# A recommender tower on one core: next-tile look-ups placed among the second half's turned rows

## The chip, the cores and the metric

One core of one Trainium2 chip runs the kernel. The metric is the device time of one execution in microseconds (us); lower is better. TensorE (PE) multiplies, VectorE (DVE) and ScalarE (ACT) copy and convert, GpSimd (POOL) issues gathers, and SyncE (SP) issues most other transfers.

## What is computed

For each of 2048 samples, 26 table rows of 128 numbers are looked up. They and the sample's dense features (27 vectors in all) are multiplied pair by pair, and the products go through three dense layers.

```python
e = jnp.stack([tbl_0[ids[:, 0]], ..., tbl_25[ids[:, 25]]], axis=1)   # 2048 x 26 x 128
sd = jnp.einsum('bfd,bd->bf', e, dense)
ss = jnp.einsum('bfd,bgd->bfg', e, e)
pairs = ss[:, iu, ju]                                                 # f < g
z = jnp.concatenate([dense, sd, pairs], axis=1)
h = jnp.concatenate([z, dense], axis=1)
h = jnp.maximum(h @ W_top1 + b_top1, 0.0)                             # 607 -> 512
h = jnp.maximum(h @ W_top2 + b_top2, 0.0)                             # 512 -> 256
y = h @ W_top3                                                        # 256 -> 1
```

## The kernel before

The samples go in 8 tiles (t = 0 to 7) of 256, each of two halves (u = 0, 1) of 128. All of a tile's 27 vectors must stand in `vectors`, with the feature dimension on the partitions, before its products.

- **Look-ups.** Ten small tables stay in SBUF. VectorE makes one-hot rows out of the ids (`make_onehot`, four units per pair of tables, in a ring of four), and TensorE multiplies tables by them: `look_up(t, pair)` is 32 matmuls (L509, L511) into one PSUM bank. From tile 2 on, ScalarE makes the fourth unit of pairs 1 to 4. Tile 1's pairs 0 and 1 are looked up early, in tile 0.
- **Gathers.** The other 16 tables' rows come by indirect DMAs of GpSimd (L464), 16 per half, in four groups g of four. `turn(t, u, [g])` transposes one group into a PSUM bank (L523). GpSimd may refill a half's rows once the blocks of the tile before, up to that half's last turned one, are done.
- **Copies out.** `block_out` copies a block out of its bank into `vectors`: look-ups and even groups by ScalarE (L756), odd groups by VectorE (L978). The four banks `ps_v` go round in the order of `number_of`.
- **Products.** `multiply(t, k, part)`, k = 0 to 3, is 64 small matmuls (L540). k = 0, 1 need the first half, k = 2, 3 the second. `gram_out` copies them out (ScalarE for even k, VectorE L985 for odd).
- **Regroup.** SP sends the tile's products to HBM and reads them back in another layout in nine transfers, in time for the next tile's layers. In the last tile each half goes by itself (`half_out`, `half_back`).
- **Layers.** While tile t's vectors are collected, `layer1(t-1, m)` (m = 0 to 3, 12 matmuls each, L555 to L572), `layer2(t-1, m)` (two, 12 matmuls each) and `layer3` run for the tile before. `layer1(t-1, 0)` waits for `x_split` (VectorE's `split_x`, L995) ahead of its first matmul, then for `pairs_hi` and `pairs_lo`. In the last tile `half_layer1` to `half_layer3` do both halves, after everything else.

Each engine's order is written out by hand. On TensorE, a middle tile is: look_up 0, layer3 of t-2, turn (0, g=0), look_up 1, turn, look_up 2, turn, look_up 3, turn, look_up 4; layer1 and multiply of the first half in turns; turn (1, g=0, 1), multiply, turn (1, g=2, 3), layer1 m=3; then multiply of the second half among layer2. VectorE and ScalarE follow the same order in their own queues, and each waits in it.

Of the kernel before, what the change touches and what calls it, by code (L numbers as in the profile page):

```python
# [82 lines left out]
def turned_block(u, g):  # L83
# [6 lines left out]
IN_LATER_TILES = ([0, turned_block(0, 0), 1, turned_block(0, 1), 2, turned_block(0, 2), 3, turned_block(0, 3), 4]  # L90
                  + [turned_block(1, g) for g in range(GB)])
# [10 lines left out]

def number_of(t, b):

    if t == 0:
        return IN_FIRST_TILE.index(b)
    before = t * BLOCKS - (len(EARLY) if t > 1 else 0)
    return before + [c for c in IN_LATER_TILES if (t, c) not in EARLY].index(b)

# [6 lines left out]
def half_done(t, u):  # L116

    return max(number_of(t, turned_block(u, GB - 1)), number_of(t, LB - 1))

# [28 lines left out]
def build_dlrm_tower(nc, ids, looked_ids, dense, tables, small_tables, w1_pairs, w1_dense, b1, w2, b2, w3, eye,  # L148
# [3 lines left out]
    with ctx:  # L152
# [225 lines left out]
        def _(sp):  # L378
# [56 lines left out]
            half_back(sp, 0, range(len(ROWS)))  # L435
            half_out(sp, 1)
            half_back(sp, 1, LAST_BY_SP)
            store(tiles - 2)
# [31 lines left out]
        def _(pe):  # L470
# [14 lines left out]
            def look_up(t, pair):  # L485

                if t == 0:
                    pe.wait_ge(lo_made, 2 * pair + 2)
                early = (t, pair) in EARLY
                if early:  # L490
                    if pair == 0:
                        pe.wait_ge(spread_out, LB)
                    sums, done = ps_h[pair], early_summed
                else:
                    number = number_of(t, pair)
                    bank_free(number)
                    sums, done = ps_v[number % V_BANKS], turned[number % V_BANKS]
                for n in range(UNITS):
                    unit = unit_number(t, pair) * UNITS + n
                    if by_act(t, pair, n):  # L500
                        pe.wait_ge(act_onehot_made, act_units(t, pair, n))
                    else:
                        pe.wait_ge(onehot_made, dve_units(t, pair, n))
                    for c in range(UC):
                        for h in range(2):
                            l, chunk = 2 * pair + h, n * UC + c
                            to = sums[:, h * TILE:(h + 1) * TILE]
                            a = onehot[:, unit % RING, c, h, :]
                            nc.tensor.matmul(to, table_hi[:, l, chunk, :], a, start=chunk == 0 and h == 0, stop=False,  # L509
                                             skip_group_check=True)  # L510
                            last = nc.tensor.matmul(to, table_lo[:, l, chunk, :], a, start=False,  # L511
                                                    stop=chunk == CHUNKS - 1, skip_group_check=True)
                    if n < UNITS - 1:
                        last.then_inc(onehot_used, 1)
                last.then_inc(done, 1)
# [11 lines left out]
            def multiply(t, k, part):  # L527
                if k % (BATCHES // SUBS) == 0 and part == 0:
                    pe.wait_ge(x_put, t + 1)
                    for bank in range(V_BANKS):  # L530
                        pe.wait_ge(vectors_out[bank], uses_to(bank, half_done(t, k * SUBS // BATCHES)))
                    if t == 1:
                        pe.wait_ge(early_out, len(EARLY))
# [121 lines left out]
            for t in range(1, tiles):  # L655
                if t >= 2:
                    look_up(t, 0)
                    layer3(t - 2)
                turn(t, 0, [0])
                if t >= 2:  # L660
                    look_up(t, 1)
                turn(t, 0, [1])
                look_up(t, 2)
                turn(t, 0, [2])
                look_up(t, 3)
                turn(t, 0, [3])
                look_up(t, 4)
# [8 lines left out]
                multiply(t, 1, 0)  # L676
                if t == tiles - 1:
                    break
                turn(t, 1, range(0, GB // 2))
                multiply(t, 1, 1)  # L680
                turn(t, 1, range(GB // 2, GB))
                layer1(t - 1, 3)
# [59 lines left out]
        def _(act):  # L742
# [67 lines left out]
            def half_layer_out(u, step):  # L810
# [3 lines left out]
                if step < M1:  # L814
                    bias = b1_sb[:, step:step + 1]
                    if (u, step) == (0, 0):
                        act.wait_ge(products, tiles * BATCHES)
# [68 lines left out]
            for t in range(1, tiles):  # L886
                if t >= 2:
                    make_onehot(t, 1)
                    block_out(t, 0)
                    layer_out(t - 2, M1 + M2)  # L890
                block_out(t, turned_block(0, 0))
                if t >= 2:
                    make_onehot(t, 2)
                    block_out(t, 1)
# [7 lines left out]
                block_out(t, turned_block(0, 2))  # L902
                if t >= 2:
                    make_onehot(t, 4)
                block_out(t, 3)
                round_x(t - 1)
# [7 lines left out]
                block_out(t, turned_block(1, 2))  # L914
                layer_out(t - 1, 3)
                if t == tiles - 1:
                    break
                layer_out(t - 1, M1)
# [4 lines left out]
            layer_out(t - 1, M1)  # L923
            layer_out(t - 1, M1 + 1)
            half_back(act, 1, LAST_BY_ACT)
            half_layer_out(0, 0)
            layer_out(t - 1, M1 + M2)
            for step in range(1, M1):
                half_layer_out(0, step)
            for m in range(M2):  # L930
# [7 lines left out]
        def _(dve):  # L938
# [147 lines left out]
            for t in range(1, tiles):  # L1086
                put_x(t)
                if t >= 2:
                    make_onehots(t, 1)
                    make_onehots(t, 2)  # L1090
                block_out(t, turned_block(0, 1))
# [3 lines left out]
                make_onehots(t, 3)  # L1095
                make_onehots(t, 4)
# [3 lines left out]
                for m in range(M1 - 1):  # L1100
# [13 lines left out]
            t = tiles - 1  # L1114
            dve.wait_ge(last_weights_in, 32)
            nc.vector.tensor_tensor(last_wd[:, 0:UPPER1], last_wd[:, 0:UPPER1], last_wd[:, UPPER1:], ALU.add
                                    ).then_inc(last_summed, 1)
            gram_out(t, 1)
            block_out(t, turned_block(1, 1))
            block_out(t, turned_block(1, 3))  # L1120
            split_r1(t - 1, M1 - 1)
            gram_out(t, 3)
            for m in range(M2):
                weigh(t - 1, m)
            for u in range(SUBS):
# [66 lines left out]
```

## Time and profile before

| | us |
|---|---|
| median of 3 runs | 376.37 |
| lowest and highest | 376.01, 378.49 |
| the profiled execution | 377.07 |
| its span | 375.2 |

The profile tells of one execution. Its span is from the first to the last instruction. "Busy" is the time in which an engine executes; the chain of waits and the timeline tell what ended an idle stretch. A matmul's end is modelled, and two matmuls in a row overlap, so distances between starts are the better measure. PEclk 1.00 is TensorE's clock at 2.4 GHz, 0.50 at 1.2 GHz.

### The profile page before, as it was taken

Reading aid. Unit: us, or ns where it says so; the run is one execution under the profiler, and the core shown is the slowest. Engines: PE = TensorE matmul, PEld = TensorE weight load, DVE = VectorE, ACT = ScalarE, POOL = GpSimd, SP = SyncE. Lnnn points to the kernel's source line nnn. Section 1 sums busy time; section 2 is a strip of 40 time slices with the busy share of each in tenths; the row PEclk is TensorE's granted clock in tenths of the full one; section 3 lists DMA queues with packets and bytes.
Section 4 is the critical chain, followed back from the end, with each engine's and each line's share of the span. In section 5 each row is a group of like instructions: output and inputs, shape, how many; then the busy total and the mean of one; then the engine's idle time right before and its main releaser. Section 6 shows DMA issues by size and latency. Waiting matters only on the chain.

```text
span 375.2 us, 14110 instructions
## 1 busy us (share of the span) xinstructions
PE 337.3 (90%) x6260; PEld 314.0 (84%) x6260; DVE 196.8 (52%) x416; ACT 181.1 (48%) x305; POOL 265.1 (71%) x260
## 2 busy tenths in 40 slices
PE   1888678799999979999999979999999979998886
PEld 1788677787899969998999869998999969997875
DVE  3799473765276444755276434655366435653110
ACT  6786201424248621784248531784358521784132
POOL 5777777887777777777777777777777777776000
PEclk9989959999999989999999989999999989999899
DMA  7667497572255324642365414643365324642210
GB/s 253 190 214 225 83 162 191 155 180 70 86 163 153 96 57 129 163 128 75 85 171 147 101 53 121 169 124 82 87 174 148 93 52 140 156 162 73 72 50 0
DMA packets 35240, 47.23 MB, mean 126 GB/s; under 512 B 9562, under 2 KB 25324, under 8 KB 35180
## 3 DMA queue, kind: packets, MB, share of 16 engines
q1 hardware_dynamic: 23953, 28.95, 26.0%
q0 software_dynamic: 8192, 16.79, 18.4%
q8 instruction: 49, 0.80, 0.9%
q10 hardware_dynamic: 3035, 0.59, 0.9%
q14 instruction: 11, 0.09, 0.1%
HBM read 39.23 MB, written 7.74 MB: 125 GB/s over the span
## 4 chain that ended last, share of the span: by engine, by line
PE 40%; POOL 33%; issue 12%; DMA 6%; ACT 5%; DVE 3%; POOLq 0%; SPq 0%; ACTq 0%; DVEq 0%
POOL rows L464 33%; PE ps_v L509 8%; PE ps_v L511 8%; PE ps_g L540 5%; DMA rows<-in_tbl,idx 4%; PE ps_h L555 4%; PE ps_v L523 3%; PE ps_h L556 3%; ACT table_hi L828 2%; DVE onehot L963 2%; DMA staging<-in_looked_ids 1%; PE ps_h L613 1%; PE ps_h L509 1%; PE ps_h L511 1%; PE ps_h L588 1%
## 5 line engine op out<-in xcount | busy, mean ns | idle before, releaser
L464 POOL DMA_INDIRECT rows<-in_tbl,idx x256 | 264.9, 1035 | 80.2 <-issue 75.9
L509 PE MATMUL ps_v<-onehot,table_hi 128*128 128x256 f32 x608 | 150.2, 288 | 3.8 <-DVE onehot L963 3.8
L511 PE MATMUL ps_v<-onehot,table_lo 128*128 128x256 f32 x608 | 146.8, 283 | 0.0
L509 PEld LDWEIGHTS ps_v<-onehot,table_hi 128*128 128x128 f32 x608 | 116.6, 192 | 5.3 <-DVE table_lo L1045 2.8
L511 PEld LDWEIGHTS ps_v<-onehot,table_lo 128*128 128x128 f32 x608 | 116.8, 192 | 0.0
L963 DVE TENSOR_SCALAR onehot<-spread,rown_sb 128x512 fp32r<-128x512 int32 x184 | 81.9, 503 | 22.3 <-PE ps_v L511 14.9
L756 ACT COPY vectors<-ps_v 128x512 f32<-128x512 f32 x70 | 43.9, 642 | 44.9 <-PE ps_v L523 29.4
L540 PE MATMUL ps_g<-vectors 128*32 128x27 f32 x4096 | 57.0, 200 | 8.1 <-issue 6.9
L540 PEld LDWEIGHTS ps_g<-vectors 128*32 128x32 f32 x4096 | 48.4, 116 | 18.8 <-issue 11.4
L523 PE MATMUL ps_v<-eye_sb,rows 128*128 128x128 f32 x256 | 38.7, 282 | 10.8 <-DMA rows<-in_tbl,idx 9.5
L963 DVE TENSOR_SCALAR onehot<-staging,rown_sb 128x512 fp32r<-128x512 int32 x80 | 35.5, 501 | 13.1 <-PE ps_v L511 8.0
L523 PEld LDWEIGHTS ps_v<-eye_sb,rows 128*128 128x128 f32 x256 | 28.5, 142 | 15.8 <-DMA rows<-in_tbl,idx 11.0
L801 ACT ACTIVATE work<-ps_h,b_sb 128x256 f32<-128x256 f32 x28 | 13.3, 476 | 50.0 <-PE ps_h L572 50.0
L1006 DVE TENSOR_TENSOR r_lo<-work,r_hi 128x256 fp32r<-128x256 f32 x28 | 11.9, 426 | 47.6 <-ACT r_hi L802 39.7
L768 ACT ACTIVATE onehot<-spread,rown_sb 128x512 fp32r<-128x512 int32 x32 | 21.4, 716 | 28.0 <-PE ps_v L511 28.0
L978 DVE COPY vectors<-ps_v 128x512 f32<-128x512 f32 x32 | 22.1, 690 | 22.8 <-PE ps_v L523 22.8
L772 ACT ACTIVATE onehot<-onehot,ones 128x1024 fp32r<-128x1024 f32 x24 | 27.7, 1154 | 0.8
L556 PE MATMUL ps_h<-pairs_hi,w_lo 128*128 128x256 f32 x84 | 22.6, 295 | 0.0
L555 PE MATMUL ps_h<-pairs_hi,w_hi 128*128 128x256 f32 x84 | 22.4, 292 | 0.0
L805 ACT ACTIVATE work<-ps_h,b_sb 128x256 f32<-128x256 f32 x14 | 6.7, 476 | 25.1 <-PE ps_h L588 25.1
L555 PE MATMUL ps_h<-r_hi,w_hi 128*128 128x256 f32 x56 | 18.4, 328 | 0.0
L768 ACT ACTIVATE onehot<-staging,rown_sb 128x512 fp32r<-128x512 int32 x16 | 10.7, 716 | 14.1 <-PE ps_v L511 14.1
(78 smaller groups left out, 365.7 us busy)
## 6 DMA issues: line engine op xcount, KB each, us to landing
grams_out<-work SPq DMA_DIRECT2D x7, 864.0 KB, 4.5
spread<-ids_copies SPq DMA_DIRECT2D x20, 256.0 KB
rows<-in_tbl,idx POOLq DMA_INDIRECT x256
staging<-in_small_tables SPq DMA_DIRECT2D x5, 512.0 KB, 5.2
staging<-ids_copies SPq DMA_DIRECT2D x10, 256.0 KB
work<-in_small_tables SPq DMA_DIRECT2D x3, 512.0 KB
rows<-in_small_tables SPq DMA_DIRECT2D x2, 512.0 KB, 4.3
half_grams_out<-work SPq DMA_DIRECT2D x2, 432.0 KB, 2.6
```

What stands on the lines that cost most here:

```text
L464: nc.gpsimd.indirect_dma_start(rows[u][:, v, :], None, tables[f], bass.IndirectOffsetOnAxis(ap=idx[:, t, u, f:f + 1], axis=0),).then_inc(r ...
L509: nc.tensor.matmul(to, table_hi[:, l, chunk, :], a, start=chunk == 0 and h == 0, stop=False, skip_group_check=True)
L511: last = nc.tensor.matmul(to, table_lo[:, l, chunk, :], a, start=False, stop=chunk == CHUNKS - 1, skip_group_check=True)
L523: last = nc.tensor.transpose(ps_v[number % V_BANKS][:, n * P:(n + 1) * P], rows[u][:, v, :], eye_sb[:])
L540: last = nc.tensor.matmul(ps_g[k % GRAM_BANKS][c * COLUMNS:(c + 1) * COLUMNS, q, 0:VECTORS], vectors[:, first:first + 2 * COLUMNS - 1:2], ...
L555: nc.tensor.matmul(to, w_hi, a_hi, start=first, stop=False)
L556: nc.tensor.matmul(to, w_lo, a_hi, start=False, stop=False)
L756: nc.scalar.copy(to, frm).then_inc(vectors_out[bank], 1)
L768: last = nc.scalar.activation(to[:, c], spread_place(now), ACT.Abs, bias=rown_sb[:, chunk:chunk + 1], scale=-1.0)
L772: nc.scalar.activation(to, to.bitcast(F32), ACT.Relu, bias=ones[:, 0:1], scale=-1.0).then_inc(act_onehot_made, 1)
L963: last = nc.vector.tensor_scalar(onehot[:, unit % RING, c, :, :], spread_place(unit_number(t, pair)), rown_sb[:, chunk:chunk + 1], None, A ...
L978: nc.vector.tensor_copy(to, frm).then_inc(vectors_out[bank], 1)
```

## The change

The list of blocks is one sequence over all tiles. Look-ups 0 and 1 of tile t+1 stand among the turned blocks of tile t's second half. The last quarter of look-up 1 is done after the last products. Layer 1's fourth part goes up between the first turned blocks of the second half. In the first half, turned block g stands behind look-up g+1, where it stood ahead of it. The copies of the two look-ups wait for the tile's last products. In the last tile, layers 2 and 3 of tile 6 go among the turned blocks, and two parts of the first half's layer 1 among the second half's products. ScalarE and VectorE follow. SP stores tile 6's result before it sends the second half's products.

```diff
-IN_LATER_TILES = ([0, turned_block(0, 0), 1, turned_block(0, 1), 2, turned_block(0, 2), 3, turned_block(0, 3), 4]
-                  + [turned_block(1, g) for g in range(GB)])
+IN_LATER_TILES = [turned_block(0, 0), 2, turned_block(0, 1), 3, turned_block(0, 2), 4, turned_block(0, 3)]
...
+def sequence(tiles):
+
+    blocks = [(0, b) for b in IN_FIRST_TILE]
+    for t in range(1, tiles):
+        last = [(t, turned_block(1, g)) for g in range(GB)]
+        if t < tiles - 1:
+            last = last[0:2] + [(t + 1, 0), last[2], (t + 1, 1), last[3]]
+        blocks += [(t, b) for b in IN_LATER_TILES] + last
+    return blocks
...
+def own_uses(bank, t, number):
+
+    own = [n for n in range(number + 1) if n % V_BANKS == bank and SEQUENCE[n][0] <= t]
+    return uses_to(bank, own[-1])
...
@@ sync
             half_back(sp, 0, range(len(ROWS)))
+            store(tiles - 2)
             half_out(sp, 1)
             half_back(sp, 1, LAST_BY_SP)
-            store(tiles - 2)
...
@@ tensor
             for t in range(1, tiles):
-                if t >= 2:
-                    look_up(t, 0)
-                    layer3(t - 2)
                 turn(t, 0, [0])
                 if t >= 2:
-                    look_up(t, 1)
-                turn(t, 0, [1])
-                look_up(t, 2)
-                turn(t, 0, [2])
-                look_up(t, 3)
-                turn(t, 0, [3])
-                look_up(t, 4)
+                    layer3(t - 2)
+                for g in range(1, GB):
+                    look_up(t, g + 1)
+                    turn(t, 0, [g])
...
                 multiply(t, 1, 0)
+                turn(t, 1, [0])
+                layer1(t - 1, 3)
+                multiply(t, 1, 1)
+                turn(t, 1, [1])
                 if t == tiles - 1:
                     break
-                turn(t, 1, range(0, GB // 2))
-                multiply(t, 1, 1)
-                turn(t, 1, range(GB // 2, GB))
-                layer1(t - 1, 3)
+
+                look_up(t + 1, 0)
+                turn(t, 1, [2])
+                look_up(t + 1, 1, range(0, UNITS - 1))
+                turn(t, 1, [3])
                 multiply(t, 2, 0)
...
                 multiply(t, 3, 1)
+                look_up(t + 1, 1, [UNITS - 1])
...
             t = tiles - 1
-            multiply(t, 1, 1)
-            turn(t, 1, range(GB))
+            layer2(t - 1, 0)
+            turn(t, 1, [2])
+            layer2(t - 1, 1)
+            turn(t, 1, [3])
+            layer3(t - 1)
             multiply(t, 2, 0)
-            layer1(t - 1, 3)
+            half_layer1(0, 0)
             multiply(t, 2, 1)
+            half_layer1(0, 1)
             multiply(t, 3, 0)
             multiply(t, 3, 1)
-            for m in range(M2):
-                layer2(t - 1, m)
-            half_layer1(0, 0)
-            layer3(t - 1)
-            for m in range(1, M1):
+            for m in range(2, M1):
                 half_layer1(0, m)
...
@@ scalar, block_out
+                    if t >= 2 and b == 0:
+
+                        act.wait_ge(products, t * BATCHES)
...
@@ vector
                 make_onehots(t, 3)
+                block_out(t, turned_block(0, 1))
                 make_onehots(t, 4)
                 block_out(t, turned_block(0, 3))
                 split_x(t - 1)
                 split_pairs(t - 1)
...
+                gram_out(t, 1)
                 block_out(t, turned_block(1, 1))
-                gram_out(t, 1)
+                make_onehots(t + 1, 1)
                 block_out(t, turned_block(1, 3))
-                split_r1(t - 1, M1 - 1)
-                make_onehot(t + 1, 0, UNITS - 1)
+                make_onehots(t + 1, 2)
                 weigh(t - 1, 0)
                 weigh(t - 1, 1)
                 gram_out(t, 3)
```

## Rows read from the trace of the kernel before

**Rows 1.** The page: busy time, share of the span and instructions of each engine.
```profile
PE 337.3 (90%) x6260; PEld 314.0 (84%) x6260; DVE 196.8 (52%) x416; ACT 181.1 (48%) x305; POOL 265.1 (71%) x260
```

**Rows 2.** Gathers' line; stretch: length; busy of PE, PEld, DVE, ACT, POOL; clock, DMA.
```profile
L464 POOL DMA_INDIRECT rows<-in_tbl,idx x256: 940/945/2072, 2.9 to 344.4; - x128
...
113.40:155.65 42.25, 40.09 (x770) 37.30 (x769) 21.30 (x46) 20.52 (x35) 32.48 (x32) 0.96 0.41 111
```

**Rows 3.** Timeline of TensorE: start, us, line, operation, idle before and its releaser.
```profile
93.94 0.66 PE L523 MATMUL ps_v<-eye_sb,rows 128*128 128x128 f32 x4 [1.05 <-DMA rows<-in_tbl,idx]
...
102.89 0.39 PE L509 MATMUL ps_v<-onehot,table_hi 128*128 128x256 f32 x1
...
136.05 0.66 PE L523 MATMUL ps_v<-eye_sb,rows 128*128 128x128 f32 x4 [2.12 <-DMA rows<-in_tbl,idx]
...
146.38 0.38 PE L509 MATMUL ps_v<-onehot,table_hi 128*128 128x256 f32 x1
...
231.31 0.39 PE L509 MATMUL ps_v<-onehot,table_hi 128*128 128x256 f32 x1
...
271.19 0.38 PE L509 MATMUL ps_v<-onehot,table_hi 128*128 128x256 f32 x1
```

**Rows 4.** Stretches of 2 us (columns as in rows 2): TensorE behind, and in, a wait.
```profile
138.00:140.00 2.00, 2.00 (x69) 1.72 (x69) 0.53 (x2) 0.84 (x2) 1.39 (x3) 0.50 0.15 37
...
66.00:68.00 2.00, 0.53 (x53) 0.53 (x53) 1.91 (x5) 0.00 (x0) 1.70 (x2) 1.00 0.19 51
```

**Rows 5.** Timeline of TensorE: pieces of a tile, by their starts.
```profile
83.12 0.28 PE L555 MATMUL ps_h<-x_hi,wd_hi 128*128 128x256 f32 x1
...
90.29 1.09 PE L523 MATMUL ps_v<-eye_sb,rows 128*128 128x128 f32 x8
91.31 0.73 PE L540 MATMUL ps_g<-vectors 128*32 128x27 f32 x58
...
94.35 0.36 PE L555 MATMUL ps_h<-x_hi,wd_hi 128*128 128x256 f32 x1
...
95.95 0.97 PE L540 MATMUL ps_g<-vectors 128*32 128x27 f32 x64
...
284.06 0.60 PE L523 MATMUL ps_v<-eye_sb,rows 128*128 128x128 f32 x4
284.41 0.36 PE L509 MATMUL ps_v<-onehot,table_hi 128*128 128x256 f32 x1
...
288.24 0.60 PE L523 MATMUL ps_v<-eye_sb,rows 128*128 128x128 f32 x4
```

**Rows 6.** Timeline of VectorE: the copy of a turned block and split_x behind it.
```profile
81.42 0.68 DVE L978 COPY vectors<-ps_v 128x512 f32<-128x512 f32 x1
82.02 0.41 DVE L995 TENSOR_TENSOR x_lo<-x,x_hi 128x256 fp32r<-128x256 f32 x1
```

**Rows 7.** Timeline of TensorE: the last turned block, products directly behind it.
```profile
347.22 0.66 PE L523 MATMUL ps_v<-eye_sb,rows 128*128 128x128 f32 x4 [0.99 <-DMA rows<-in_tbl,idx]
348.82 0.93 PE L540 MATMUL ps_g<-vectors 128*32 128x27 f32 x64 [0.94 <-issue]
```

**Rows 8.** The tail: timelines of VectorE and TensorE, and stretches (DMA share, GB/s last).
```profile
344.88 0.61 DVE L985 COPY work<-ps_g 128x432 f32<-128x432 f32 x1
...
353.50:354.00 0.50, 0.50 (x77) 0.50 (x69) 0.43 (x1) 0.40 (x1) 0.00 (x0) 1.00 0.00 0
...
354.49 0.61 DVE L985 COPY work<-ps_g 128x432 f32<-128x432 f32 x1 [0.54 <-PE ps_g L540]
...
361.00:361.50 0.50, 0.50 (x7) 0.50 (x6) 0.00 (x0) 0.09 (x1) 0.00 (x0) 1.00 0.05 5
...
365.78 0.83 PE L613 MATMUL ps_h<-work,staging 128*128 128x128 f32 x6
```

**Rows 9.** Timelines of VectorE and ScalarE: tile 0's last products, its pairs rounded.
```profile
68.19 0.61 DVE L985 COPY work<-ps_g 128x432 f32<-128x432 f32 x1 [0.29 <-PE ps_g L540]
...
80.58 0.84 ACT L788 CAST pairs_hi<-work 128x768 fp32r<-128x768 f32 x1 [1.61 <-DMA work<-grams_out]
```

More of the change, by code:

```diff
@@ L100 @@
 EARLY = [(1, 0), (1, 1)]
+def sequence(tiles):
[6 more added lines that the diff above has]
+    return blocks
+SEQUENCE = sequence(8)
 def number_of(t, b):
[L105 to L108, printed above, removed]
+    return SEQUENCE.index((t, b))
 def uses_to(bank, number):
@@ L483, in spread_ids, with look_up @@
                 last.then_inc(ids_spread, 1)
-            def look_up(t, pair):
+            def look_up(t, pair, some=range(UNITS)):
                 if t == 0:
@@ L495, in look_up @@
                     number = number_of(t, pair)
-                    bank_free(number)
+                    if some[0] == 0:
+                        bank_free(number)
                     sums, done = ps_v[number % V_BANKS], turned[number % V_BANKS]
-                for n in range(UNITS):
+                for n in some:
                     unit = unit_number(t, pair) * UNITS + n
@@ L512, in look_up @@
                                                     stop=chunk == CHUNKS - 1, skip_group_check=True)
-                    if n < UNITS - 1:
-                        last.then_inc(onehot_used, 1)
-                last.then_inc(done, 1)
+                    last.then_inc(onehot_used if n < UNITS - 1 else done, 1)
             def turn(t, u, some):
@@ L530, in multiply @@
                     for bank in range(V_BANKS):
-                        pe.wait_ge(vectors_out[bank], uses_to(bank, half_done(t, k * SUBS // BATCHES)))
+                        pe.wait_ge(vectors_out[bank], own_uses(bank, t, half_done(t, k * SUBS // BATCHES)))
                     if t == 1:
@@ L816, in half_layer_out @@
                     if (u, step) == (0, 0):
-                        act.wait_ge(products, tiles * BATCHES)
+                        act.wait_ge(products, (tiles - 1) * BATCHES + BATCHES // SUBS)
                     last = nc.scalar.activation(last_r1[:, u, step, :], frm, ACT.Relu, bias=bias)
@@ L887, in _ @@
                 if t >= 2:
-                    make_onehot(t, 1)
                     block_out(t, 0)
-                    layer_out(t - 2, M1 + M2)
+                    make_onehot(t, 2)
+                    block_out(t, 1)
                 block_out(t, turned_block(0, 0))
                 if t >= 2:
-                    make_onehot(t, 2)
-                    block_out(t, 1)
+                    layer_out(t - 2, M1 + M2)
                 if t == 1:
@@ L901, in _ @@
                 block_out(t, 2)
-                block_out(t, turned_block(0, 2))
                 if t >= 2:
@@ L905, in _ @@
                 block_out(t, 3)
+                block_out(t, turned_block(0, 2))
                 round_x(t - 1)
@@ L913, in _ @@
                 block_out(t, turned_block(1, 0))
-                block_out(t, turned_block(1, 2))
                 layer_out(t - 1, 3)
@@ L917, in _ @@
                     break
+                make_onehot(t + 1, 1)
+                block_out(t, turned_block(1, 2))
                 layer_out(t - 1, M1)
@@ L921, in _ @@
             t = tiles - 1
-            gram_out(t, 2)
[L923 to L927, printed above, removed]
+            layer_out(t - 1, M1)
+            block_out(t, turned_block(1, 2))
+            layer_out(t - 1, M1 + 1)
+            layer_out(t - 1, M1 + M2)
+            half_layer_out(0, 0)
+            gram_out(t, 2)
             for step in range(1, M1):
                 half_layer_out(0, step)
+            half_back(act, 1, LAST_BY_ACT)
             for m in range(M2):
@@ L1087, in _ @@
                 put_x(t)
[L1088 to L1091, printed above, removed]
                 if t == 1:
@@ L1099, in _ @@
                 split_pairs(t - 1)
-                for m in range(M1 - 1):
+                for m in range(M1):
                     split_r1(t - 1, m)
@@ L1114, in _ @@
             t = tiles - 1
+            gram_out(t, 1)
+            block_out(t, turned_block(1, 1))
             dve.wait_ge(last_weights_in, 32)
@@ L1117, in _ @@
                                     ).then_inc(last_summed, 1)
[L1118 to L1122, printed above, removed]
             for m in range(M2):
                 weigh(t - 1, m)
+            block_out(t, turned_block(1, 3))
+            gram_out(t, 3)
             for u in range(SUBS):
```

## The prediction

> **What bounds the kernel now.** I read the page's engine shares first. TensorE is busy for 90% of the span [rows 1], so no look at shares alone can say that it is free to take work elsewhere. Then GpSimd: it issues 256 gathers, the first at 2.9 us and the last at 344.4 us [rows 2], one per 1.34 us, and in the steady part 32 of them (one tile) fill 42.25 us, of which they are busy 32.48 [rows 2]. The rest is 0.3 us between any two, so GpSimd waits for nobody, and the table rows arrive at a pace that nothing this change touches can better: one tile per 42.2 us, the last of them at 347.2 us [rows 7]. Third, TensorE tile by tile in the timeline. From one first look-up to the next it takes 39.88 us where it waited for nothing (231.31 to 271.19 [rows 3]) and 43.49 us where it waited 2.12 us for rows (102.89 to 146.38 [rows 3]). In that second kind of tile the granted clock fell to its lower level behind the wait [rows 4]: from the wait's end to the next look-up 10.33 us passed (136.05 to 146.38) against 8.95 us (93.94 to 102.89 [rows 3]), so the fall cost 1.4 us. 43.49 - 2.12 - 1.4 = 40.0: the work of a tile is the same. So rows pace the kernel at about 42.2 us, TensorE needs 40.0 us, and the 2.2 us between them is all that better filling of the wait can be worth in each tile. It is worth that only if nothing new stops TensorE for longer than 2.2 us a tile.
>
> **What the change moves.** In tile t = 1 to 6 two look-ups of tile t+1 (32 and 24 matmuls, at 3.83 us for 32 [rows 5]) and layer1(t-1, 3) go ahead of the last turned block, turn(t,1,[3]), whose rows land last. This removes the waits for rows: TensorE would reach that block about 8 us later than before, and the rows are there. It adds nothing in matmuls. But I count three places where TensorE now stands directly behind VectorE or ScalarE.
>
> A: turn(t,0,[3]) went from ahead of look_up(t,4) to behind it, directly ahead of layer1(t-1,0). VectorE's queue has block_out of that block, then split_x, and layer1 waits for split_x before its first matmul. From the start of the turn: 0.66 us for the four transposes [rows 7], 0.60 us until x_lo may start behind the copy, 0.41 us for x_lo (81.42, 82.02 [rows 6]), and 0.2 us until TensorE runs (as from the copy's end to 348.82 [rows 7]) make 1.87 us. Unhindered, a layer begins 0.41 us after the turn's start (93.94 to 94.35 [rows 5]). A costs 1.46 us per tile. In the kernel before, the copy and split_x had a whole look-up as cover. ScalarE's x_hi and pairs_hi come in time: they follow its one-hot for look_up(t,4) as before.
>
> B: multiply(t,2,0) now stands directly behind turn(t,1,[3]); before, layer1(t-1,3) stood between and hid the copy out of PSUM. The last tile of the trace shows the bare form: turn at 347.22, products at 348.82 [rows 7], 1.60 us. Before it was 0.41 + 1.60 us with the layer (93.94, 94.35, 95.95 [rows 5]); after it is 1.60 us here and the layer's 1.60 us elsewhere, so B costs 1.2 us.
>
> C: the copy of look_up(t+1,0) must wait for the tile's last product, because `vectors` is a single buffer, and turn(t+1,0,[0]) uses its bank. ScalarE's copy takes about as long as the quarter look-up kept back for that (0.96 us, a quarter of 3.83). I take 0.2 us; bounds 0 and 0.6 us.
>
> Given back: four blocks that stood in pairs (1.02 us a pair, 90.29 to 91.31 [rows 5]) now stand alone ahead of a layer or a look-up at 0.35 to 0.41 us [rows 5], about 0.4 us less.
>
> New tile by difference: 39.9 + 1.46 + 1.2 + 0.2 - 0.4 = 42.4 us; laid end to end from the same rows I get 42.2. I take **42.3 us**, bounds 41.0 (each transfer between engines shorter by 0.4 us) and 43.3. So TensorE's new tile is as long as the rows' pace: the waits for rows (1.05 and 2.12 us in tiles 1 and 2 [rows 3], and their like later) and the falls of the clock go, and waits for VectorE of the same size come.
>
> **The sum.** Tile 1 is anchored at layer1(0,0), 83.12 us before [rows 5]; with A it is 84.99. To its second-half turns 7.17 us (83.12 to 90.29) as before: 92.16. That stretch is three times a layer of 1.60 and a batch of 64 products, which is 0.79 each. Then turn, layer1, multiply, turn, look-up, turn, three quarters of a look-up: 0.41 + 1.60 + 0.79 + 0.35 + 3.83 + 0.35 + 2.87 = 10.2: 102.4 at turn(1,1,[3]). To the mark behind multiply(1,3,1): before 8.95 us with the layer, now 8.95 - 2.01 + 1.60 = 8.54: mark 1 is at 111.0. Five tiles of 42.3: mark 6 at 322.5. In tile 7 the copy of the first half's last products (gram_out(7,1) on VectorE) comes 26.4 us later (42.3 less 15.9 us: turn, look-up, turn, three quarters, 8.54): 348.9, against 344.88 before [rows 8]. It is late by 4.0 us and 1.60 us of that is the layer moved ahead of it.
>
> The tail is then a chain through HBM, since the layers that covered it are gone. First half: from the copy to the regrouped data 8.6 us (344.88 until the DMA engines fell silent at about 353.5 [rows 8]). TensorE has two parts of layer2 (12 matmuls each, as a layer1 part 1.6 us), two blocks, layer3 and one product batch in that time, about 7 us with the waits between, and then waits. Then come the rest of half_layer1 (six matmuls, 0.83 us with the modelled end [rows 8], 0.7 without), products 0.8, half_layer1 0.9, products 1.6 us = 4.0, and 0.1 until VectorE copies. Second half: from its copy to the regrouped data 6.75 us (354.49 to about 361.2 [rows 8]); 0.1; and from the first of half_layer1(1,0)'s products on regrouped data to the end as before, 375.2 - 365.78 = 9.4 us [rows 8]. Sum 8.6 + 4.1 + 6.75 + 0.1 + 9.4 = 29.0. End of the span: 348.9 + 29.0 = 377.9 us, against 375.2: 2.7 us more. The profiled execution was itself 377.07 us, its span 375.2, and the median of the three runs 376.37. I add the difference to the median: **379.1 us**.
>
> GpSimd stays out of the way, narrowly: gathers for the second half of tile 2 begin at about 113.5 us [rows 2] and now also need look_up(2,1) done (its bank is counted in), at 111.0 + 0.9. Of the same sort is the regroup through HBM: in tile 0 it took from 68.19 to 80.58 us, 12.4 us [rows 9], and layer1 now wants it about 16 us after the mark, where five look-ups of 3.83 us and more stood between (over 20 us): some 2 us of room once ScalarE has rounded it.
>
> **The rivals.**
> 1. Rows go on being the bound (chance 0.20). If A, B and C together come to less than about 1.7 us a tile, TensorE catches up with the rows and reaches turn(7,1,[3]) at 347.2. It would have to be 6 us earlier than I have it, 1 us a tile. Then products at 348.82, 5.1 us to the last copy (353.9), and 6.75 + 0.1 + 9.4: 370.2 us, 5.0 less: **371.4 us**, faster. For it: VectorE has idle time in the second half. Against it: the 1.60 us is measured, and A is a dependency in queue order.
> 2. Half of the loss (0.15): tiles of 41.5 us end 4 us earlier, 375 us, no change.
> 3. The clock falls at the new gaps (0.08). Rows speak for both: it fell behind a wait of 2.12 us (0.50 [rows 4]) and not in 66 to 68 us, with TensorE busy for 0.53 us of 2 [rows 4]. A at 1.46 us is shorter than either. If it fell once a tile: 6 x 1.2 us, 386 us, slower. The Trainium skill ("TensorE: Matmul & The Clock Gate", HAM oscillation) tells of a loop whose every tile waits and restarts on the halved clock, paying half of the throttled time each tile; by that the kernel before already paid in some tiles, which the trace bears out with 1.4 us, and the new gaps would renew it.
> 4. Regrouped data comes late (0.07): with the next ids' broadcast right behind the grams on SP's queue it needs over 14.5 us; 1 us a tile is 6 us, 385 us.
>
> **How the numbers follow.** A run can be told from no change at about 1%: 372.6 to 380.1 us. The forecast has 0.50, its own range 376 to 382.5, of which 0.17 lies above 380.1. Faster 0.20 (rival 1); slower 0.17 + 0.08 + 0.07 = 0.32; within 1% 0.33 + 0.15 = 0.48. The range of 371 to 383.5 takes in rivals 1 and 2 and leaves out 3 and 4.
>
> **What would show it.** Right: no waits of TensorE for rows after tile 2; a gap of about 1.4 us ahead of each layer1(t-1,0), ended by x_lo, and of 1 us ahead of multiply(t,2,0); marks 42.3 us apart; the lower clock gone between 120 and 345 us; a wait of TensorE for regrouped half data in the tail. Wrong: waits for rows still there in tiles 5 to 7, which means that the new waits are smaller than I priced them, and an end near 370.

## The result and the profile after

| | before | changed | ratio, 95% interval |
|---|---|---|---|
| first comparison, median | 376.19 us | 385.98 us | 1.0234 [1.0144, 1.0324] |
| again, beside 19 runs of before | 375.46 us | 385.07 us | 1.0278 [1.0223, 1.0333] |

The change makes the kernel 2.3 to 2.8% slower; the second interval lies above 2% as a whole. Here and below, medians are of all executions, and a ratio leaves out those over 1.5% above the fastest of their kernel and is taken to the kernel before as measured beside that run (medians of 374.5 to 375.6 us). The forecast was 379.1 us, its range ended at 383.5: the sign of the likeliest case was right, the size was not.

Two executions of the changed kernel were profiled. The first was the slowest of its five (span 388.7 us) and began late; the rows below are from the second, `after_again` (span 380.9 us), unless they say otherwise. In both kernels the execution's time is its span plus 1.87 us. The page of the second, engine shares and the granted clock in 40 slices:

```profile
span 380.9 us, 14116 instructions
...
PE 333.3 (87%) x6260; PEld 309.7 (81%) x6260; DVE 190.1 (50%) x416; ACT 180.4 (47%) x305; POOL 265.5 (70%) x260
...
PEclk9999979899999999999999999999999999999898
```

Against [rows 1], TensorE has the same matmuls and 4 us less busy time (the clock hardly falls between 60 and 350 us), in a span that is 5.7 us longer. Who waits for whom (engine, line, releaser: us in total, times, longest):

```profile
PE ps_g L555 <- issue: 8.8, 9, 2.4
PE ps_h L570 <- DVE x_lo L1016: 8.5, 7, 1.2
PE ps_g L555 <- DVE vectors L999: 4.1, 4, 1.2
...
PEld ps_h L628 <- DMA work<-half_grams_out: 4.0, 2, 3.0
...
PE ps_h L628 <- DMA work<-half_grams_out: 3.6, 2, 2.8
```

No wait for rows is left, where the kernel before had one in most tiles [rows 3]. In their place stand the two waits behind VectorE that the prediction calls A and B, and two for the regrouped halves. The line with "issue" holds idle time ahead of products with no releaser in the profile. Three of B's six waits (0.94, 0.83 and 0.94 us) are in it, so B is three waits of 0.98 to 1.18 us by the one line and three by the other; the fourth in the line of `vectors` is in tile 0. Most of the rest are stops in tile 0, to which the experiments come back. The timeline of TensorE around A and B (start, us, line, operation, idle before and its releaser), and the marks:

```profile
108.52 0.38 PE L526 MATMUL ps_v<-onehot,table_hi 128*128 128x256 f32 x1
...
123.30 0.60 PE L538 MATMUL ps_v<-eye_sb,rows 128*128 128x128 f32 x4
...
125.11 0.36 PE L570 MATMUL ps_h<-x_hi,wd_hi 128*128 128x256 f32 x1 [1.21 <-DVE x_lo L1016]
...
142.51 0.60 PE L538 MATMUL ps_v<-eye_sb,rows 128*128 128x128 f32 x4
...
144.21 0.97 PE L555 MATMUL ps_g<-vectors 128*32 128x27 f32 x64 [1.09 <-DVE vectors L999]
...
320.70 0.39 PE L526 MATMUL ps_v<-onehot,table_hi 128*128 128x256 f32 x1
```

A: from the turn to the layer 1.81 us, where [rows 5] have 0.41. B: from the turn to the products 1.70 us, where [rows 7] have 1.60. The first and last rows are marks 1 and 6, the quarter look-up behind a tile's last products: 212.2 us for five tiles, 42.4 each. The timeline of VectorE shows what stands in A:

```profile
123.94 0.69 DVE L999 COPY vectors<-ps_v 128x512 f32<-128x512 f32 x1 [4.34 <-PE ps_v L538]
124.55 0.41 DVE L1016 TENSOR_TENSOR x_lo<-x,x_hi 128x256 fp32r<-128x256 f32 x1
```

and that of ScalarE when the other operand of split_x was made:

```profile
122.86 0.40 ACT L803 CAST x_hi<-x 128x256 fp32r<-128x256 f32 x1
```

VectorE was idle for 4.34 us before this copy. In the last 0.7 us of them, from 123.26 us on, x_hi was there and split_x (0.41 us) could have been done, but its queue put it behind a block that TensorE had yet to turn. The tail, VectorE's and TensorE's timelines, which answer to [rows 8]:

```profile
347.50 0.60 DVE L1006 COPY work<-ps_g 128x432 f32<-128x432 f32 x1
...
356.73 0.60 PE L628 MATMUL ps_h<-work,staging 128*128 128x128 f32 x2 [2.85 <-DMA work<-half_grams_out]
...
362.58 0.61 DVE L1006 COPY work<-ps_g 128x432 f32<-128x432 f32 x1 [10.10 <-PE ps_g L555]
...
370.00 0.90 PE L628 MATMUL ps_h<-work,staging 128*128 128x128 f32 x5 [0.80 <-DMA work<-half_grams_out]
```

and stretches of it (length; busy of PE, PEld, DVE, ACT, POOL; clock, DMA share, GB/s):

```profile
354.00:356.50 2.50, 0.00 (x0) 0.00 (x0) 0.00 (x0) 0.00 (x0) 0.00 (x0) 1.00 0.18 43
356.70:362.50 5.80, 5.58 (x207) 5.04 (x207) 0.00 (x0) 1.25 (x3) 0.00 (x0) 0.71 0.01 3
...
370.00:373.80 3.80, 3.46 (x16) 2.73 (x17) 0.00 (x0) 0.62 (x2) 0.00 (x0) 0.58 0.00 0
```

From 354.0 to 356.5 us no engine works: a few hundred packets under 512 bytes, on their way back, are nearly all that moves. Behind each of the two waits the clock is low. From the first copy to the end of the span 33.4 us pass, where I had 29.0.

### The profile page after: what moved, and what is told of

The parts are those of the page before. It is cut to its first block, busy times and chain, and to the rows that moved or that the text cites. A ratio compares the mean times of both kernels' runs of the same rounds, so it can differ in the third digit from the quotient of the medians.

```text
span 388.7 us, 14116 instructions
## 1 busy us (share of the span) xinstructions
PE 337.8 (87%) x6260; PEld 313.6 (81%) x6260; DVE 189.8 (49%) x416; ACT 180.3 (46%) x305; POOL 266.0 (68%) x260
## 4 chain that ended last, share of the span: by engine, by line
PE 72%; DMA 9%; DVE 6%; SPq 5%; ACT 4%; issue 3%; ACTq 0%; DVEq 0%
PE ps_v L526 17%; PE ps_v L528 16%; PE ps_g L555 11%; PE ps_h L570 7%; PE ps_v L538 6%; DMA spread<-in_looked_ids 5%; PE ps_h L571 5%; PE ps_h L587 3%; DVE onehot L984 2%; PE ps_h L628 2%; DVE vectors L999 2%; SPq L426 2%; ACT table_hi L848 2%; PE ps_h L603 1%; SPq L428 1%
## 5 line engine op out<-in xcount | busy, mean ns | idle before, releaser
L526 PE MATMUL ps_v<-onehot,table_hi 128*128 128x256 f32 x608 | 153.3, 292 | 4.4 <-DVE onehot L984 4.4
L528 PE MATMUL ps_v<-onehot,table_lo 128*128 128x256 f32 x608 | 149.1, 285 | 0.7 <-issue 0.7
L526 PEld LDWEIGHTS ps_v<-onehot,table_hi 128*128 128x128 f32 x608 | 118.2, 194 | 9.1 <-issue 7.1
L528 PEld LDWEIGHTS ps_v<-onehot,table_lo 128*128 128x128 f32 x608 | 118.4, 195 | 0.0
L984 DVE TENSOR_SCALAR onehot<-spread,rown_sb 128x512 fp32r<-128x512 int32 x184 | 78.8, 490 | 24.3 <-PE ps_v L528 9.9
L984 DVE TENSOR_SCALAR onehot<-staging,rown_sb 128x512 fp32r<-128x512 int32 x80 | 34.4, 492 | 12.2 <-DMA staging<-in_looked_ids 5.5
L570 PE MATMUL ps_h<-pairs_hi,w_hi 128*128 128x256 f32 x84 | 21.3, 282 | 0.0
L571 PE MATMUL ps_h<-pairs_hi,w_lo 128*128 128x256 f32 x84 | 21.3, 281 | 0.0
L570 PE MATMUL ps_h<-x_hi,wd_hi 128*128 128x256 f32 x28 | 10.5, 373 | 8.5 <-DVE x_lo L1016 8.5
```

The lines of the kernel that those rows point to most:

```text
L570: nc.tensor.matmul(to, w_hi, a_hi, start=first, stop=False)
L571: nc.tensor.matmul(to, w_lo, a_hi, start=False, stop=False)
L984: last = nc.vector.tensor_scalar(onehot[:, unit % RING, c, :, :], spread_place(unit_number(t, pair)), rown_sb[:, chunk:chunk + 1], None, A ...
```

## The experiments

The theory after the result: tiles are paced by A and B (tile theory), and the tail by the way through HBM and by the clock. The rivals were that the loss sits in one of the two places only, or in a late start.

### Each wait undone: turn_back, layer_back, both_back

The changed kernel again, as the one to compare with:

> The changed kernel as it is, once more, since its one profile had a start that was 3 us later than that of the kernel before (a broadcast of ids in tile 0 landed later) and a clock at 0.50 in its last 25 us. If both are chance of that execution, its span is 381 to 384 us, look-up marks stay 42.0 us apart, and mark 1 lies near 111 us. If they belong to the change, mark 1 is again near 114 us and the clock falls in the tail again. Tile theory (waits behind VectorE pace the tiles): no waits for rows. Tail theory: the waits for the regrouped halves and the low clock are there again.

It measured 385.07 us. Its mark 1 was at 108.5 us, in the first execution at 114.3. The chain of waits of the first execution has half of the reason, and the same step of the second beneath it (start, us, what):

```profile
56.43 11.53 DMA spread<-in_looked_ids
```
```profile
56.31 8.66 DMA spread<-in_looked_ids
```

A broadcast of ids in tile 0 landed 2.9 us later, long before anything the change touches. A stop among tile 0's products was 1.6 us longer (3.70 us against 2.08); the last 1.2 us are not accounted for. The kernel is the same in both executions, so the late start does not belong to the change; the waits in the tiles and the low clock in the tail were there again.

turn_back undoes A:

```diff
-IN_LATER_TILES = [turned_block(0, 0), 2, turned_block(0, 1), 3, turned_block(0, 2), 4, turned_block(0, 3)]
+IN_LATER_TILES = [turned_block(0, 0), 2, turned_block(0, 1), 3, turned_block(0, 2), turned_block(0, 3), 4]
...
-                for g in range(1, GB):
-                    look_up(t, g + 1)
-                    turn(t, 0, [g])
+                look_up(t, 2)
+                turn(t, 0, [1])
+                look_up(t, 3)
+                turn(t, 0, [2, 3])
+                look_up(t, 4)
```

> One part undone: the first half's last turned block stands ahead of look_up(t,4) again, so that its copy and split_x have a look-up as cover. Tile theory: the 1.2 us wait ahead of layer1(t-1,0) is gone in all seven tiles and marks come 40.7 us apart instead of 42.0; by tile 6 TensorE is 7 us ahead and near the rows, total 6 to 8 us below the changed kernel (about 377 us). Tail theory (the loss sits behind the last products, tiles are paced by rows anyway): less than 2 us.

378.04 us, ratio to before 1.0065 [1.0031, 1.01]: 7.0 us below the changed kernel, within the 6 to 8 expected. No wait for x_lo is left. Tiles came to 41.6 us rather than 40.7, 0.9 us less than in after_again, where A was priced at 1.4 us by the starts. Two stops of 0.7 us with no semaphore behind them stand in one of the five tiles; such stops are in after_again too, so they do not explain the difference, and it stays open.

layer_back undoes B (ScalarE's and VectorE's queues follow):

```diff
                 turn(t, 1, [0])
-                layer1(t - 1, 3)
+                if t == tiles - 1:
+                    layer1(t - 1, 3)
                 multiply(t, 1, 1)
...
                 turn(t, 1, [3])
+                layer1(t - 1, 3)
                 multiply(t, 2, 0)
```

> The other part undone alone: layer1(t-1,3) stands between the last turned block and the second half's products again, in tiles 1 to 6. Tile theory: the 1.0 us wait ahead of multiply(t,2,0) is gone, marks 41.0 us apart, total 4 to 6 us below the changed kernel (about 379 us). Tail theory: less than 2 us.

381.02 us, 1.0176 [1.0113, 1.0238]: 4.0 us below the changed kernel, tiles of about 41.2 us, at the lower edge of what was expected.

> Both parts undone. Tile theory: TensorE needs 39.9 us per tile, less than the rows' 42.2, so the waits for rows come back in tiles 5 to 7 and rows pace the end: last turned block at 347 to 349 us, total 9 to 12 us below the changed kernel (373 to 376 us), little or nothing below the kernel before if the tail is as long as in the changed kernel. Tail theory: same total as the changed kernel within 2 us.

377.09 us, 1.0049 [1.0014, 1.0083]: 8.0 us below, not the 11 that the two give one by one. Rows set the pace again. Among the waits of both_back is:

```profile
PE ps_v L538 <- DMA rows<-in_tbl,idx: 7.1, 6, 1.9
```

Six waits for rows, the last ahead of turn(7,1,[3]) at 346.9 us. Of some 9.6 us that the change costs, undoing the two waits gives back 8. With both gone, what is left of the change is still 0.5% above the kernel before. That number holds the new last tile as well, so it does not price the early look-ups alone.

### The last tile: last_only, tail, all3

last_only is the kernel before with the changed last tile (the TensorE part of the diff; the other engines follow):

```diff
             t = tiles - 1
+            turn(t, 1, [0])
+            layer1(t - 1, 3)
             multiply(t, 1, 1)
-            turn(t, 1, range(GB))
+            turn(t, 1, [1])
+            layer2(t - 1, 0)
+            turn(t, 1, [2])
+            layer2(t - 1, 1)
+            turn(t, 1, [3])
+            layer3(t - 1)
             multiply(t, 2, 0)
-            layer1(t - 1, 3)
+            half_layer1(0, 0)
             multiply(t, 2, 1)
+            half_layer1(0, 1)
             multiply(t, 3, 0)
             multiply(t, 3, 1)
-            for m in range(M2):
-                layer2(t - 1, m)
-            half_layer1(0, 0)
-            layer3(t - 1)
-            for m in range(1, M1):
+            for m in range(2, M1):
                 half_layer1(0, m)
```

> The kernel before with the last tile's order of the change alone (tiles 1 to 6 as before). If the change's new tail is itself a loss: layers 2 and 3 stand ahead of the last turned block, which comes 4 to 5 us later than 347 us since TensorE had only 1 us to spare there, the waits for the regrouped halves appear, and the total is 1 to 4 us above the kernel before. If the tail's order is a gain that the look-ups then lose: 2 to 4 us below it.

379.01 us, 1.0094 [1.0062, 1.0126]: the new last tile is a loss by itself, of 2.3 to 4.7 us. Its stretches of 3.5 us with the wait for regrouped data, and of the products and half layers behind it:

```profile
349.00:352.50 3.50, 0.92 (x59) 0.69 (x45) 0.00 (x0) 0.07 (x1) 0.00 (x0) 0.95 0.22 49
352.50:359.00 6.50, 6.46 (x207) 5.90 (x207) 0.00 (x0) 1.25 (x3) 0.00 (x0) 0.50 0.01 3
```

In the kernel before, layers of tile 6 stood where TensorE now has nothing, and the second half's last products were done at 354.5 [rows 8]; here they are done at 359.1.

tail is the changed kernel with one thing undone, the first half's layer 1 among the products (and ScalarE's gram_out(7,2) ahead of it):

```diff
             multiply(t, 2, 0)
-            half_layer1(0, 0)
             multiply(t, 2, 1)
-            half_layer1(0, 1)
             multiply(t, 3, 0)
             multiply(t, 3, 1)
-            for m in range(2, M1):
+            for m in range(M1):
                 half_layer1(0, m)
```

> The changed kernel, but all four parts of the first half's layer 1 stand behind the second half's products, as in the kernel before. Transfer theory (TensorE waits 2.85 us for the regrouped first half while the second half's products stand behind it, so that the second half's way through HBM starts late): the four batches of products follow the last turn in a row, the second half's data is regrouped 7 us behind them, about 6 us earlier than in the changed kernel, and the end comes 5 to 7 us earlier (about 379 us). Rival (the wait only changes its place, since the first half's layers still need the regrouped data): 0 to 2 us.

382.56 us, 1.0208 [1.0152, 1.0264]: 2.5 us below the changed kernel, half of what the transfer theory wanted, and with an interval that overlaps the changed kernel's [1.0223, 1.0333]. The products did not run in a row: TensorE stopped for 2.31 and 2.11 us among them. all3 puts the three edits together:

> Both blocks undone as in both_back, and the tail's order undone as in tail. Transfer theory: last turned block at 347 us as the rows set it, products in a row until 352, regrouped at 359, 9.4 us more: span 368 to 369, total about 370 us, 1 to 2% below the kernel before. Rival: like both_back, 377 us.

375.13 us, 0.9992 [0.9953, 1.003]: as the kernel before, and 5 us above what I expected. Its products in the tail, TensorE's timeline:

```profile
346.92 1.25 PE L555 MATMUL ps_g<-vectors 128*32 128x27 f32 x121 [0.42 <-issue]
350.58 1.36 PE L555 MATMUL ps_g<-vectors 128*32 128x27 f32 x128 [2.41 <-issue]
354.31 0.33 PE L555 MATMUL ps_g<-vectors 128*32 128x27 f32 x7 [2.37 <-issue]
```

256 products, and two stops of 2.4 us in the middle of batches, where no instruction waits for a semaphore. Together they are as long as the 5 us that are missing; that they make all of it is not shown.

### The stops among the products: all3_shift, before_shift

Between the two stops lie exactly 128 products, which are 256 instructions with their weight loads. If a stop follows the place in the instruction stream, instructions added far ahead of it must move it. 26 small matmuls (52 instructions) were added at 6 us, where TensorE was idle for 4.4 us:

```diff
                 spread_ids(pair)
+                if pair == 1:
+                    for _ in range(26):
+                        nc.tensor.matmul(ps_v[3][:, 0:64], pick[:, 0:1].to_broadcast([NL, P]), ids_row[:, 0:64],
+                                         start=True, stop=True)
```

> all3 with the same 26 small matmuls at 6 us. Position theory: the stops among the second half's products, after 121, 128 and before the last 7 in both kernels that have the products in a row, come 26 products earlier: after about 95 and again after 128 more. Rival (a stop is a wait for a semaphore or a buffer of the work itself): they stay after 121 and 249. Total within 2 us of all3.

TensorE's timeline:

```profile
349.22 3.20 PE L555 MATMUL ps_g<-vectors 128*32 128x27 f32 x223 [0.41 <-issue]
353.72 0.49 PE L555 MATMUL ps_g<-vectors 128*32 128x27 f32 x33 [1.30 <-issue]
```

The stop after 249 products is now after 223, 26 earlier, as the position theory says. The one expected after 95 was not there. Tile 0 shows the same twice more. In its second half all the kernels here without the 26 matmuls stop after 203 products with 53 to go, and both kernels with them after 177, with 79 to go (all3, then all3_shift):

```profile
61.05 2.99 PE L555 MATMUL ps_g<-vectors 128*32 128x27 f32 x203 [0.83 <-DVE vectors L1001]
66.45 0.96 PE L555 MATMUL ps_g<-vectors 128*32 128x27 f32 x53 [2.41 <-issue]
```
```profile
66.56 2.60 PE L555 MATMUL ps_g<-vectors 128*32 128x27 f32 x177 [0.83 <-DVE vectors L1005]
70.18 1.06 PE L555 MATMUL ps_g<-vectors 128*32 128x27 f32 x79 [1.02 <-issue]
```

In its first half the stop after 159 products (44.8 us in all3) came after 133. The total was 373.82 us, 0.996 [0.9914, 1.0007], the lowest of all kernels here, but not clear of the kernel before.

> The kernel before with 26 small matmuls (52 instructions with their weight loads, read by nobody) in TensorE's idle 4.4 us at 6 us: the same number of added instructions as in before_late, and no late start. Position theory (TensorE's instructions come in blocks of a fixed size, and where a block ends among dense products it stops): the stop of 2.2 us seen in before_late among the last tile's products is here too, and the total is 2 to 4 us above the kernel before, so that before_late's late start of 3 us cost nothing by itself. Rival (before_late lost its time to the late start): no stop there, total as before within 1 us.

```profile
347.14 0.72 PE L540 MATMUL ps_g<-vectors 128*32 128x27 f32 x58
348.86 1.35 PE L540 MATMUL ps_g<-vectors 128*32 128x27 f32 x128 [1.00 <-issue]
352.87 0.26 PE L540 MATMUL ps_g<-vectors 128*32 128x27 f32 x6 [2.65 <-issue]
```

The kernel before, with nothing changed but 52 instructions whose result is read by nobody, has two stops 128 products apart in its last tile, and costs 377.9 us, 1.0067 [1.0036, 1.0098]. That the stops go by the position in the instruction stream is shown. How much of the 2.3 us they make is not, for the added matmuls did not fit into the idle stretch. They took 5.4 us where 4.4 were idle, and a later wait ahead of a look-up grew from 1.9 to 5.7 us (55.1 us; in all3_shift from 2.1 to 5.6). Tile 0's second half of products began 5.2 us later in before_shift and 5.5 us in all3_shift, and mark 1 came 3.9 us later in both. So both runs had the late start that they were meant to be without.

That the engine waits at a stop for its instructions is my reading of it, not shown, but something in the traces fits it. A DMA queue that the profile calls "instruction" moved 49 packets of some 16 KB in all3 and 50 in all3_shift. TensorE went on 2.2 to 3.3 us after such a packet at each of these eight stops:

| run | packet at, us | TensorE went on at, us |
|---|---|---|
| all3 | 347.9, 351.7 | 350.58, 354.31 |
| tail | 355.7, 359.0 | 357.92, 361.37 |
| before_shift | 346.5, 349.9 | 348.86, 352.87 |
| all3_shift | 351.4 | 353.72 |
| before, tile 0 | 64.2 | 67.47 |

At the stop that was missing in all3_shift, the packet had come at 343.4 us, more than 5 us ahead of the products. Why it came early there stays open. The Trainium skill ("Runtime: NRT & Kernel Launch", Instruction fetch mechanics) says that an engine's instructions are refilled in blocks of 16 KiB, 256 instructions, and that the cost of crossing from one to the next is mostly hidden. The 256 agrees with the distance measured; for products of 128 rows by 27, two instructions for some 12 ns of work each, up to 2.65 us were not hidden.

### The clock: kept_busy, both_busy, all3_busy

```diff
+            def keep_busy(n):
+                for _ in range(n):
+                    nc.tensor.matmul(ps_v[0][:, 0:TILE], table_hi[:, 0, 0, :], w1_hi[:, 0, 0:TILE], start=True, stop=True)
...
             multiply(t, 2, 0)
+            keep_busy(20)
             half_layer1(0, 0)
...
+            keep_busy(20)
             half_layer1(1, 0)
```

> The changed kernel with 20 more matmuls (2.3 us, their result is read by nobody) ahead of each of the two waits for regrouped halves, so that TensorE isn't idle in them. Clock theory (the clock fell to 0.50 behind these waits, and the products and half layers behind them took up to twice as long): the clock stays at 1.00 and the end comes 2 to 4 us earlier than in the changed kernel. Rival (the chain through HBM sets the end and the low clock costs nothing there): no change within 1 us.

380.88 us, 1.0171 [1.0097, 1.0244], 4.2 us below the changed kernel. The granted clock over its span (slices of a fortieth):

```profile
PEclk9989859899999999999999999999999999999999
```

Regrouped data was used 8.6 and 7.3 us behind the two copies (9.2 and 7.4 in after_again), the clock no longer fell behind the waits, and the half layers (0.89 us each instead of up to 1.9) ended earlier. From the first copy to the end its trace has 30.3 us, where after_again has 33.4. The intervals of the two ratios, [1.0097, 1.0244] and [1.0223, 1.0333], overlap by a little, so the 4.2 us are less sure than the clock and the 3.1 us of the traces.

> both_back with 6 and 20 matmuls, read by nobody, in the two waits for regrouped halves (0.3 us with a stop of 0.6 and 1.0 us in the products behind it; 2.6 and 0.8 us). Clock theory: the half layers behind the second wait run at the full clock, 1.5 to 2.5 us earlier than in both_back: about 375 us, the same as the kernel before. Rival: no change within 1 us.

375.28 us, 1.0014 [0.998, 1.0048], against both_back's 1.0049: the right direction and a full clock in the tail, but the intervals overlap.

> all3 with 18 and 16 matmuls, read by nobody, between its batches of second-half products. In all3 TensorE stood still for 2.4 us twice inside these batches, after 121 and again after 128 products, with no semaphore to wait for, and the clock fell to 0.50 behind it. Clock theory: with TensorE busy there, the clock holds, the half layers behind take half as long, and the total falls by 2 to 4 us to about 372 us, 0.5 to 1% below the kernel before. Rival (instructions can't be brought fast enough, and the added ones lengthen that): same total as all3 or 1 us more.

377.73 us, 1.0071 [1.0037, 1.0105]: 2.6 us worse than all3. The first stop of 1.84 us after 121 products stayed, the added matmuls went on top of it, and the products ended at 359.1 us instead of 354.6. The clock still fell behind that stop (0.64 from 352 to 356 us). So the edit is a loss, and it did not test what the clock costs there.

### A late start: before_late, after_late

```diff
                 if m == 0:
                     pe.wait_ge(x_split, t + 1)
+                if (t, m) == (0, 0):
+                    for _ in range(26):
+                        nc.tensor.matmul(to, wd_hi[:, c], w1_hi[:, 0, 0:TILE], start=True, stop=True)
```

> The kernel before with 26 more matmuls (3.05 us, result read by nobody) ahead of tile 1's first layer: a late start of TensorE, as a late broadcast in tile 0 gives it by chance. Slack theory (TensorE waits for rows in nearly every tile, so it has room): the waits for rows in tiles 1 to 4 get shorter by 3 us in all and the total moves by less than 1 us. Rival (TensorE paces both kernels alike): 3 us more.

> The changed kernel with the same 26 matmuls at the same place. Slack theory: it has no wait for rows left that could take them up, so every later mark and the end come 3 us later (about 388 us), and gathers of tile 2's second half wait for look_up(2,1). Rival: the same shift as in before_late, whatever that is.

after_late took 388.38 us, 1.0381 [1.032, 1.0443], 3.3 us over the changed kernel, and each layer3 came about 6 us later than in after_again (5.7 us in tile 1). The added matmuls are half of that; tile 0's stop was 2.1 us longer in this execution (4.17 us against 2.08). before_late took 378.97 us, 1.0127 [1.0068, 1.0187], not the 1 us that I expected. In its profile the last rows were turned at 344.2 us, no later than before (347.2 [rows 7]). That does not prove slack, since rows come at another pace in each execution: before_shift turned them at 343.1 us. It then stopped for 2.19 us ahead of its last 6 products, just where before_shift does. before_shift loses half of the 4 us with as many added instructions. How much of either loss belongs to stops and how much to a late start stays open: both began late, and their intervals overlap.

## Why the prediction was wrong

**GpSimd and rows: right.** 256 gathers kept GpSimd busy for 265.3 us against 264.9 before. The pace is not as fixed as the prediction has it: over all traces here they took 260.9 to 268.2 us. GpSimd waited for TensorE at the second half of tile 2 only in executions that began late, 3.6 us in the first.

**A: right,** 1.40 us by the starts against 1.46. In the sum I added the whole 1.87 us for it to 83.12, which puts mark 1 0.4 us too late. **B:** 1.70 us from turn to products against 1.60. **C and the pairs:** within the tile's sum. **The tile: right,** 42.4 us against 42.3, and the waits for rows and the falls of the clock in the tiles are gone as the prediction said. That waits for VectorE of the same size took the place of waits for rows is shown by turn_back (7.0 us) and layer_back (4.0 us).

**The first half's last copy:** 347.5 us against 348.9, since this execution's mark 1 was 2.5 us earlier than mine. In the first execution it was 3.3 us later.

**The tail is the step that failed:** "8.6 + 4.1 + 6.75 + 0.1 + 9.4 = 29.0". Its links are the right ones, and its sizes too small. By the rows of after_again it is 33.4 us:

| link | predicted | measured | 
|---|---|---|
| first copy to regrouped products | 8.6 | 356.73 - 347.50 = 9.2 |
| to the second half's copy | 4.1 | 362.58 - 356.73 = 5.85 |
| that copy to regrouped products | 6.85 | 370.00 - 362.58 = 7.4 |
| to the end | 9.4 | 380.9 - 370.00 = 10.9 |

The second and fourth are 3.25 of the 4.4 us too long. Their matmuls are those that the prediction counted, and they ran in part on the lower clock (0.71 and 0.58 in the stretches above). I had seen both waits of TensorE coming and gave them no price for the clock, although [rows 4] and the 1.4 us worked out from [rows 3] were in hand. I applied them to gaps of 1.5 us in the tiles (rival 3), where the clock held, and not to those of 2.9 and 3.2 us in the tail, where it fell. With the clock held, in kept_busy, the four links are 8.6, 4.9, 7.3 and 9.6 us, 30.3 in all. So the clock is most of what was missing. The first and third link, through HBM, were 1.15 us longer than I had them.

**The base of the sum:** I added the difference of spans (2.7 us) to the median. An execution's time is its span plus 1.87 us in both kernels, so that the sum should have given 379.8. With the measured tail it is 384.2, where 385.1 and 386.0 were measured; the rest stays open. The profiled execution of the kernel before was also 1.6 us above the later median of 375.46, so that a difference taken from it makes the loss look smaller than it is.

**The rivals.** Rival 1 (rows go on as the bound) did not come true, but both_back shows its mechanism: without A and B the waits for rows are back. Its price was wrong: it was to be 5 us faster than before and was 0.5% slower, for the same tail. Rival 3 named the right mechanism at the wrong place. Its 386 us and the 385 of rival 4 are close to the measured time by luck only: the clock held in the tiles, and no matmul there waited for regrouped data (ScalarE did once, for 0.8 us). Rival 2 wanted tiles of 41.5 us, and they were 42.4.

## What to carry to other kernels

Before work is moved into a wait, list what each moved instruction had stood in front of: here it had been the cover of a PSUM copy and of a subtraction in another engine's queue, and uncovering them cost as much as the wait was worth. Where TensorE is left idle for some 2 us or more, price the work behind the wait at the lower clock too. Where two kernels differ by less than 1%, 52 added instructions that do nothing were worth as much (0.67%), so look for stops with no releaser before a small difference is put down to the edit.

## What was not expected of the hardware

- TensorE stopped for 1.0 to 2.65 us inside runs of small products, at places 256 instructions apart that move with the position in the instruction stream (121 + 128 + 7 products in all3, 223 + 33 with 26 matmuls more ahead; in tile 0 203 + 53, and 177 + 79). In tile 0 the same stop took 2.08 us in one execution of the changed kernel and 3.70 in another.
- The clock held at gaps of 1.21 and 1.09 us per tile (1.00 from 120 to 130 us and from 142 to 152 us, around one of each), and was low behind the gap of 2.85 us. The length of the gap alone did not decide it: behind tile 0's stop it stayed at 1.00 in the kernel before (2.33 us) and fell to 0.50 in after_again (2.08 us).
- The same 256 KB broadcast took 8.7 us in one execution and 11.5 in another, and a kernel without slack on TensorE keeps the difference.
